# Products of constants in TensorE's stretches of narrow products and waits, in the decay loop of a fused four-layer kernel

**Profiler page.** The page is one execution under the profiler, slowest core; times in us unless marked ns, Lnnn a source line. Parts: engine busy times, 40 slices in busy tenths (PEclk is TensorE's granted clock), DMA queues, the critical chain, the costliest instruction groups (busy, mean ns, idle before and its releaser), DMA issues. The chain is left out here.

```text
span 1980.0 us, 27337 instructions
## 1 busy us (share of the span) xinstructions
PE 1696.5 (86%) x8350; PEld 1320.1 (67%) x8350; DVE 910.2 (46%) x2089; ACT 658.4 (33%) x1142; POOL 390.7 (20%) x570
## 2 busy tenths in 40 slices
PE   5995999978999999996778569999999977879993
PEld 4553443438999999995777546767677666568883
DVE  4574655622223222230444566676666535533333
ACT  2001343444444444441211143444344312333331
POOL 3210111100111111113110121222122100653231
PEclk7896998979999999997899766778787786889997
DMA  5231554442343443435777430000000000122225
GB/s 138 61 84 47 63 71 56 60 111 92 117 147 114 129 135 114 146 102 140 245 240 253 129 94 13 25 25 25 12 24 24 18 17 11 45 52 58 59 58 125
DMA packets 191701, 172.03 MB, mean 87 GB/s; under 512 B 52591, under 2 KB 173611, under 8 KB 191588
## 3 DMA queue, kind: packets, MB, share of 16 engines
q1 hardware_dynamic: 161446, 130.31, 26.2%
q10 hardware_dynamic: 17870, 19.75, 3.6%
q0 software_dynamic: 12304, 20.96, 3.3%
HBM read 115.07 MB, written 50.00 MB: 83 GB/s over the span
## 5 line engine op out<-in xcount | busy, mean ns | idle before, releaser
L1133 PE MATMUL banks<-exp_w,exp_hT 128*128 128x192 f32 x1536 | 254.6, 326 | 0.0
L1133 PEld LDWEIGHTS banks<-exp_w,exp_hT 128*128 128x128 f32 x1536 | 251.2, 190 | 2.4
L1121 PE MATMUL banks<-exp_sls,exp_w1s 128*128 128x512 f32 x960 | 232.3, 400 | 14.0 <-DVE exp_sls L1084 14.0
L1070 ACT ACTIVATE exp_hT<-banks,exp_b1T 128x512 f32<-128x512 f32 x192 | 132.1, 688 | 261.2 <-PE banks L1121 261.2
L1121 PEld LDWEIGHTS banks<-exp_sls,exp_w1s 128*128 128x128 f32 x960 | 182.9, 192 | 51.3 <-issue 14.7
L1080 DVE TENSOR_TENSOR exp_w1s<-exp_w,exp_w1s 128x768 fp32r<-128x768 f32 x32 | 30.7, 958 | 290.6 <-ACT exp_w1s L1060 290.6
L1046 POOL DMA_DIRECT2D eo_dram<-exp_eo x128 | 70.5, 551 | 435.3 <-DVE exp_eo L1094 424.7
L1460 PE MATMUL banks<-cmb_eo,cmb_cw 128*128 128x192 f32 x512 | 106.3, 362 | 25.1 <-DMA cmb_h<-h_dram 25.1
L1460 PEld LDWEIGHTS banks<-cmb_eo,cmb_cw 128*128 128x128 f32 x512 | 93.9, 212 | 26.6 <-DMA cmb_h<-h_dram 23.7
L2895 PE MATMUL banks<-ff_wgu,moe_xsT 128*128 x368 | 92.7, 354 | 14.1 <-ACT moe_xsT L2762 13.9
L2895 PEld LDWEIGHTS banks<-ff_wgu,moe_xsT 128*128 128x128 f32 x368 | 67.0, 191 | 25.0 <-issue 25.0
(11 more groups left out here) (419 smaller groups left out, 3214.4 us busy)
## 6 DMA issues: line engine op xcount, KB each, us to landing
exp_w<-in_L_ffn_w_dram SPq DMA_DIRECT2D x32, 576.0 KB, 4.4
exp_w<-in_L_ffn_w_dram SPq DMA_DIRECT2D x32, 384.0 KB, 6.2
exp_w<-in_L_ffn_w_dram SPq DMA_DIRECT2D x64, 192.0 KB, 6.8
eo_dram<-exp_eo POOLq DMA_DIRECT2D x128, 96.0 KB
cmb_eo<-eo_dram SPq DMA_DIRECT2D x16, 768.0 KB
cmb_cw<-cwT_dram SPq DMA_DIRECT2D x16, 612.0 KB
cwT_dram<-dsp_cwT SPq DMA_DIRECT2D x16, 512.0 KB, 5.4
cwT_dram<-dec_blank SPq DMA_DIRECT2D x1, 4508.0 KB, 17.3
```

Of the source, the lines that this page charges most:

```text
L1070: nc.scalar.activation(hT[:, u, j, :], psum[:, j, :], ACT.Gelu, bias=b1T[:, bass.ds(e * HJ + j, 1)]).then_inc(s["h_ready"], 1)
L1121: mm = nc.tensor.matmul(psum[:, j, :], w1s[:, wp, 128 * j:128 * j + 128], sls[:, xp, c, :], start=(n == 0), stop=(n == len(parts) - 1))
L1133: mm = nc.tensor.matmul(psum[:, 6 + n, a * D:a * D + D], hT[:, u, j, at:at + 128], w2[:, u, j, :], start=(j == 0), stop=(j == HJ - 1))
```

**Timings so far.**

| what | value |
|---|---|
| median of 3 runs | 1979.57 us |
| lowest, highest | 1963.52, 1982.35 us |
| the profiled execution, its own time | 1982.69 us |
| its span | 1980.0 us |
| TensorE (PE) busy in the span | 1696.5 us, 86% |
| VectorE (DVE) busy | 910.2 us, 46% |
| ScalarE (ACT) busy | 658.4 us, 33% |
| GpSimd (POOL) busy | 390.7 us, 20% |
| mean granted TensorE clock, whole span | 0.866 |

**Computes.**

```python
latent = jax.nn.silu(rmsnorm(x, ln_w) @ w_comp)            # 128 wide, made in an earlier phase
q, k, v = jnp.split(latent @ w_qkv, 3, axis=-1)            # 12 heads of 16
q, k = rope(rmsnorm(q, qn_w)), rope(rmsnorm(k, kn_w))
q_f, k_f = jax.nn.elu(q) + 1.0, jax.nn.elu(k) + 1.0
...                                                        # gate and decay of each token and head
kv_states = jnp.cumsum(kv_input / safe_df_z[..., None], axis=1) * df[..., None]
z_states = jnp.cumsum(z_input / safe_df_z, axis=1) * df
out = jnp.einsum('blhd,blhde->blhe', q_f, kv_states) / den # den from q_f * z_states
attn_out = rmsnorm(out, memn_w) @ w_proj * jax.nn.silu(latent @ w_outgate)
x = x + attn_out
xn = rmsnorm(x, ffn_ln_w)
return x + (jax.nn.silu(xn @ w1) * (xn @ w2)) @ w3
```

**Change tried.** A helper `keep_busy` issues one fp32 product of two constants (the causal mask, 128x128, and the first columns of the weights of `w_qkv`) into a PSUM bank whose contents have been read and which the next real product begins anew with `start=True`. It is called five times in a full turn: 384 columns ahead of the waits of the first half of the scores, 192 columns ahead of the second half, 384 columns ahead of most waits of the values, and 192 columns ahead of each up product (two in a turn that does feed-forward work). In `scores` and `values` the one wait that protects the bank is moved ahead of the added product. No result that is used changes.

```diff
+            def keep_busy(bank, cols):
+                nc.tensor.matmul(psum[:, bank, 0:cols], causal[:, :], wqkv[:, 0:cols], start=True, stop=True)
...
             def scores(b, half_, added=None):
+                pe.wait_ge(s["masked"], 2 * b + half_)
                 if half_ == 0:
+                    keep_busy(5, 384)
                     pe.wait_ge(s["qT_ready"], b + 1)
                     pe.wait_ge(s["qkT_ready"], b + 1)
                     if added is not None:
                         pe.wait_ge(s["x3_ready"], added)
-                pe.wait_ge(s["masked"], 2 * b + half_)
+                else:
+                    keep_busy(5, 192)
                 for g in range(NHG):
...
             def values(b, u):
+                pe.wait_ge(s["x2_ready"], b)
+                keep_busy(3, 384)
                 pe.wait_ge(s["masked_p"], b + 1)
                 pe.wait_ge(s["masked"], 2 * b + 2)
                 pe.wait_ge(s["vg_ready"], b + 1)
                 pe.wait_ge(s["vgb_ready"], b + 1)
-                pe.wait_ge(s["x2_ready"], b)
...
                         pe.wait_ge(s["x3_ready"], PAIRS - 2 if isinstance(m, int) and m == PAIRS - 1 else m)
+                if n:
+                    keep_busy(bank + 1, 192)
                 for i, (wp, xp, c) in enumerate(PARTS):
```

**Effect.** Faster: a run takes 1.4% less time than it did.

The kernel with the change takes 1943.66 us (median of 3 runs, 1938.42 to 1948.88) against 1979.57 us before; the ratio is 0.9855 with a 95% interval of 0.981 to 0.990. That puts the gain at 20 to 38 us, 29 us in the middle; the difference of the two medians, 36 us, is nearer the upper end. The profiled execution has a span of 1946.6 us against 1980.0 us, and a mean granted clock of 0.904 against 0.866.

What follows compares the result with a forecast made beforehand. The prediction took TensorE to bound the decay loop. It summed 17 us added by the products and about 42 us returned by the clock to 25 us less than 1979.6, or 1955 us, range 1922 to 1995 us.

Steps and rivals of the forecast that it cites:

- The bound: Decay loop: TensorE bounds it, busy 24.18 of 26.00 and 25.45 of 26.20 us, against at most 19.12 us of VectorE.
- The main cause: Decay loop turns: the change removes nothing; what it may give back is clock, 3 us a turn, 45 us in all.
- How much clock comes back: Decay loop turns: denser work lifts about half of some 12 us at the low level per turn to full level.
- What a microsecond at the lower level is worth: Decay loop: TensorE-bound work halves when lifted to full clock, returning 3 us a turn; VectorE and its waits eat some.
- What the products cost: Added products: 2.3 us a turn, about 1.1 us on TensorE's path; 17 us over some 15 turns and the tail.
- The way to a slower kernel: Loop: narrow products still lower the clock, 2.5 us a turn added, 2015 us; slower by over 1% had chance 0.20.
- The sum: Whole kernel: 17 us added and about 42 returned, 25 us less than 1979.6, or 1955 us.

**Why the prediction was right, and where its terms were off.**

**The bound.** The forecast took TensorE as the bound of the loop, from two stretches of the kernel before in which it was busy for 24.18 of 26.00 us and for 25.45 of 26.20 us. The second of these stretches is not a whole turn; the turn is 30.1 us long, with TensorE busy for 29.09 us at a clock of 0.77, and the reading is the same. At the clock of before it was right: TensorE's busy time in ten steady turns fell from 270.7 to 240.9 us and the turns' time from 286.7 to 251.1 us, while VectorE's busy time stayed at 188.4 to 188.8 us. At full clock it no longer holds for the whole turn. Taking out some of the products made TensorE's busy time in such a turn shorter by up to 1.7 us (22.20 to 20.52 us) and left the turn as long as it was (23.3 and 23.4 us): the values start when VectorE's mask is done, 3.19 us behind the start of the second half of the scores with a 384-column product in between and 3.23 us without it.

**The main cause.** The forecast said that the added products pay only by the clock. That was right, and it is the main cause of the gain: in the ten steady turns the granted clock rose from 0.78, a mix of 2.4 and 1.2 GHz, to 1.00, 2.4 GHz throughout, and these turns became 35.6 us shorter. The whole span became 33.4 us shorter, as the rest took 2.2 us more. With the waits left where the change put them and all five products taken out, the kernel took 1973.14 us against 1971.74 us for the kernel before on that chip (ratio 0.9989, 0.9939 to 1.0039), at a clock of 0.80 in the steady turns. So the waits that the change moves gain nothing, and the products by the clock gain all.

The page "TensorE: Matmul & The Clock Gate" of the Trainium skill, in Part 1, has the engine at half rate by default, with activity as what releases it, and a table of two states, 1.2 and 2.4 GHz. The trace agrees on the levels: in windows of 1.3 us over two turns of the kernel before, the clock is 1.00 or 0.50, and between them only where a change of level falls into one. As for activity, TensorE's being busy was not enough: the clock stayed down for over 13 us in which its rows have no idle time, and with five more products a turn it stood at 1.00.

**How much clock comes back: too small.** The forecast had half of the low-clock time lifted, in all turns alike. In the ten steady turns all of it was: 0.22 of full speed missing is 2 x 0.22 x 286.7 = 126 us at the lower level before (12.6 us a turn, near the forecast's 12) and none after. In the first four turns the clock went only from 0.72 to 0.77, and they took 2.9 us longer. Two of them have no feed-forward work and so none of the added products ahead of up products, and their clock only came to 0.64 and 0.75 (0.62 and 0.63 before). The other two differ from one execution to the next: with the change they stood at 0.81 and 0.89, and with the same products of 16 stationary columns at 1.00, where all four took 105.4 us, less than the 109.9 us of before.

**What a microsecond at the lower level is worth: too large.** The forecast halved it, as if all of TensorE's work there halved. By that, the 126 us would have given 63 us, less the price of the products. They gave 35.6 us net. Two things in the rows bear on the difference. The work itself shrinks by less than half (from the start of the scores to the turning of x, the same products took 7.39 us at the lower level and 4.18 us at the upper). And at full clock VectorE's mask sets when the values start, where the forecast had VectorE and the waits on it take about 3 us in all. How the difference splits between these and the price of the products is not shown. So it is partly luck that the sum came near: too little clock was returned in the steady turns, too much time was counted for each part of it, and the gain was spread over 15 turns where ten had it. Net, the forecast had 1.7 us a turn in 15 turns, and the measured one is 3.6 us in each of ten and nothing in the others of this execution.

**What the products cost: too large, as far as it was measured.** The forecast put 1.1 us a turn on TensorE's path, what the two idle times before the scores and the values don't hold. With the three 192-column products taken out, turns at full clock took 23.0 to 23.3 us without a down product and 26.8 us with one; with the two 384-column products taken out, 23.4 and 26.7 us; with all five, 23.2 to 23.5 and 26.7 to 27.0 us. So at full clock either kind can go without a saving of more than some tenths of a microsecond. Once the slack is used, products do cost: issued twice, they lengthen a steady turn by 1.4 us. The cost of all five together at full clock stays open, since without them no steady turn kept that clock; the shortest one with the moved waits alone took 23.2 us at 0.93.

**The way to a slower kernel.** It had the kernel's own narrow products pull the clock down in spite of the change, with 2.5 us a turn added and nothing back, for 2015 us (over 15 turns that sum gives 2017 us). It didn't happen: the clock of the steady turns is 1.00, with the narrow products all in place. With 16 stationary columns in place of 128 in all five added products, the kernel took 1941.52 us, also at a clock of 1.00 in the steady turns: an added product that writes 16 partitions holds the clock as well as one that writes 128. Whether narrow products pulled the clock down before is not shown by this.

**The sum.** Forecast 1955 us, 25 us less than before; measured 1943.66 us, 36 us less by the medians and 29 us by the ratio of 0.9855. The range of 1922 to 1995 us holds it, and it is faster by 1.0 to 1.9%. The terms that were mis-sized are the clock given back, too small, and the time that it is worth and the price of the products, both too large; they partly cancel.

**What to carry to other kernels.**

Where TensorE bounds a loop and the profile's windows show its granted clock moving between the two levels, the time at the lower level, halved, is an upper bound of what to hope for; here 126 us at that level in ten turns were worth 35.6 us after the price of the products, and another engine set part of the pace once the clock was full. A few products of constants into a bank that is begun anew next can buy it, and they cost least where the engine has slack at full clock. Look at the clock of each kind of turn by itself: the same helper held it at 1.00 in the ten steady turns, which have feed-forward work, and left it at 0.64 and 0.75 in two turns without. There twice the products brought 0.81 and 0.87, and 52.0 us in place of 55.6 us for the two. And look at more than one execution: with the same order of products, the turns between these two and the steady ones stood at 0.81 and 0.89 in one profile and at 1.00 in another.

**What the runs showed of the hardware that I had not expected.**

TensorE's clock stayed at the lower level while the engine's row says it is busy all the time. These are windows of the kernel before, in a steady turn with a down product:

```profile
1495.30:1496.60 1.30, 0.62 (x5) 0.42 (x6) 1.09 (x4) 0.76 (x3) 1.30 (x4) 1.00 0.19 54
1496.60:1497.90 1.30, 1.30 (x12) 1.08 (x12) 1.27 (x4) 1.25 (x6) 1.03 (x2) 0.53 0.29 82
1497.90:1499.20 1.30, 1.30 (x6) 1.30 (x6) 1.17 (x3) 1.28 (x3) 0.00 (x0) 0.50 0.00 0
...
1508.30:1509.60 1.30, 1.30 (x11) 0.58 (x11) 0.22 (x1) 0.24 (x1) 0.00 (x0) 0.50 0.00 0
1509.60:1510.90 1.30, 1.30 (x7) 1.23 (x7) 0.00 (x0) 0.76 (x2) 0.00 (x0) 0.72 0.00 0
1510.90:1512.20 1.30, 1.30 (x10) 1.30 (x9) 0.00 (x0) 0.00 (x0) 0.00 (x0) 1.00 0.00 0
```

It fell after an idle time of 0.68 us, stayed down for over 13 us of unbroken busy time (scores, feed-forward, values), and rose in the 24 instructions of the down product. A profile's busy share therefore doesn't tell whether the clock is granted. Nor does the length of an idle time: this fall came after one of 0.68 us, and in a kernel with three 192-column products a turn the clock stayed at 1.00 behind one of 1.44 us. In the ten steady turns TensorE was idle for 16.0 us at a mean clock of 0.78 before, for 19.5 us at 0.93 with the three products of 192 columns, for 17.1 us at 0.94 with the two of 384, and for 10.2 us at 1.00 with all five.

The second surprise is that the number of stationary columns of the added products made no difference to the clock: 16 and 128 both gave 1.00 in the steady turns. What it is in the added products that counts was not isolated further.
